# A graph kernel's edge loop: rows of a source tile padded to 128 instead of 256, and its source one-hots compared as 16-bit integers

## The chip, the cores and the metric

One core of a Trainium2 chip runs the whole program. The metric is device time in microseconds of one execution; the profile of one execution gives the time of each engine: TensorE (PE, with its weight loads PEld), VectorE (DVE), ScalarE (ACT), GpSimd (POOL) and SyncE (SP). A q behind an engine's name (PEldq, DVEq) marks instructions that the engine's sequencer runs itself, such as register arithmetic or the load of a value into a register.

## The reference

Four graph layers, each behind a layer norm and a relu, run on 3125 nodes of 64 features and 103125 directed edges. The change touches the fourth layer alone, which is, cut to what matters:

```python
x_i = node_attrs[source]; x_j = node_attrs[target]
z = jnp.concatenate([x_i, x_j, edge_attrs], axis=-1)
h = jax.nn.sigmoid(z @ W_f + b_f) * jax.nn.softplus(z @ W_s + b_s)
message = jax.ops.segment_sum(h, source, num_segments=node_attrs.shape[0])
```

Behind it a batch norm over the nodes gives the output.

## The kernel before

The nodes lie in 25 tiles of 128. While the first three layers run, POOL writes each edge's row (32 features, source, target: 34 words) into a table in device memory, `table_e`, sorted by the tile of its source: the rows of a tile are padded to a multiple of SPAN = 256, so that every span of 256 rows has one source tile. The padding rows have a source that no node has.

The fourth layer then walks over the table in fours: a four is four chunks of 128 edges. There are 214 fours. A four goes through these steps; `k` counts the four in a loop body that holds four of them:

- SP loads its 512 rows into one of four slots (`load`, L320).
- POOL gathers 128 rows of `table_q` (the target's projection) for each chunk: four indirect DMAs (`gather`, L393).
- DVE builds the four one-hots of the source's place in its tile, 128 edges by 128 places each (`source_rows`, L760), in two instructions of two chunks: the place numbers `lane` plus 128 times the span's tile (`tile_at`) are compared with the source, in float32.
- PE turns the one-hots and the edge rows (`turn`, L1189 and L1192), ACT copies them from PSUM.
- PE multiplies (`products`): L1204 with the edge weights, then for each chunk three products with the three bf16 parts of the source tile's projection, `p3` (L1207). Where this tile lies in `p3` depends on the edge table, so PE first loads the number of the tile from memory into a register: `group_tiles` (L249) reads it, checks its range, and gives the addresses of what follows.
- DVE adds the gathered rows (`add_rows`, L772), ACT and DVE compute the gate and the message (`logs`, `softplus`, `gate`, `message`).
- PE adds the message to the sums of the source tile (`scatter`, L1218, three products for each chunk), whose place in PSUM again depends on the tile: `group_tiles` is called once more.

Each engine runs its own program in order, and semaphores tie them. PE's order, with `products` two and `turn` three fours ahead of `scatter`, is written out by hand:

```python
            with pe.Fori(0, whole) as i:
                for k in range(4):
                    products(i, k + 2)
                    turn(i, k + 3)
                    scatter(i, k)
```

DVE's body is `source_rows(i, k + 2)`, `softplus(i, k)`, `add_rows(i, k + 1)`, `message(i, k)`. Ahead of the loop a matmul counts for each span the tiles that have begun (L1175), and DVE makes `tile_of` and `tile_at` from it (L747, L748).

Of the kernel before, what the change touches and what calls it, by code (L numbers as in the profile page):

```python
# [6 lines left out]
FEAT = 64  # L7
N_EDGES = 103125
P = 128
# [27 lines left out]
SPAN = 256  # L37
FOURS = -(-((N_EDGES + TILES * (SPAN - 1)) // SPAN) // 2)
SPANS = 2 * FOURS
# [14 lines left out]
def gnn_program(nc, x, src_cols, dst_cols, dst_rows, src_lines, edges, e16, sage_wl, sage_bl, sage_wr, sage_we,  # L54
# [7 lines left out]
    with ExitStack() as ctx:  # L62
# [12 lines left out]
        def views(base, wanted, limit):  # L75
            found, at = {}, 0
            for name, words, dt in wanted:
# [55 lines left out]
                  for b in range(2))  # L133
# [3 lines left out]
        M = views(adj, [("p3", TILES * 3 * FEAT, bf16), ("lane", P, f32),  # L137
                        ("lane_i", P, i32), ("pay", 4 * 4 * PAYLOAD, f32), ("gq", 2 * 512, f32),
# [6 lines left out]

        pq = M["pq"].rearrange("p (t w) -> p t w", t=TILES)

# [66 lines left out]
        s_oh3 = sem("s_oh3"); s_tr = sem("s_tr"); s_ct = sem("s_ct"); s_z = sem("s_z"); s_add = sem("s_add")  # L214
# [32 lines left out]
        def group_tiles(eng, i, k):  # L247

            return [eng.value_load(M["tile_of"][0:1, ds(i * 8 + (2 * k + h), 1)], min_val=0, max_val=TILES - 1)  # L249
                    for h in range(2)]  # L250
# [13 lines left out]
        def _(sp):  # L264
# [50 lines left out]
            spans = table_e[0:TABLE, :].rearrange("(s r c) w -> r s (c w)", r=P, c=2)  # L315

            def load(i, k):
                sp.wait_ge(s_tr, i * 4 + (k + 1))
                sp.wait_ge(s_add, i * 4 + (k + 1))
                sp.dma_start(pay(k).bitcast(i32).rearrange("p (s w) -> p s w", s=2),  # L320
                             spans[:, ds(i * 8 + 2 * k, 2), :]).then_inc(s_pay[k], 16)
# [13 lines left out]
        def _(pool):  # L335
# [47 lines left out]
            g.iota(M["lane_i"], pattern=[[1, P]], base=0, channel_multiplier=0)  # L383
# [16 lines left out]
            gather(FOURS // 4, 0)  # L400
            gather(FOURS // 4, 1)

        @block.vector
        def _(v):
# [342 lines left out]
            dve.tensor_scalar(M["tile_of"][0:1, :], bank(5, SPANS)[0:1, :], -1.0, None, ALU.add)  # L747
            link(dve.tensor_scalar(M["tile_at"], bank(5, SPANS), -1.0, float(P), ALU.add, ALU.mult))  # L748
            dve.tensor_copy(M["lane"], M["lane_i"])
# [57 lines left out]
            with v.Fori(0, FOURS // 4) as i:  # L807
# [5 lines left out]
            softplus(FOURS // 4, 0)  # L813
            add_rows(FOURS // 4, 1)
            message(FOURS // 4, 0)
            softplus(FOURS // 4, 1)
            message(FOURS // 4, 1)
# [19 lines left out]
        def _(act):  # L837
# [132 lines left out]
            with act.Fori(0, FOURS // 4) as i:  # L970
# [4 lines left out]
            gate(FOURS // 4, 0)  # L975
            logs(FOURS // 4, 1)
            gate(FOURS // 4, 1)
# [4 lines left out]
        def _(pe):  # L982
# [192 lines left out]
            mm(bank(5, SPANS), ones[0:TILES, :], M["reached"][0:TILES, :], start=True, stop=True).then_inc(s_reached, 1)  # L1175
# [6 lines left out]
            def turn(i, k):  # L1182

                slot = k % 4
                pe.wait_ge(s_oh3, i * 4 + (k + 1))
                if k >= 1:
                    pe.wait_ge(s_ct, i * 4 + k)
                for c in range(4):
                    mm(bank(5)[:, P * c:P * (c + 1)], M["oh"][:, 512 * slot + P * c:512 * slot + P * (c + 1)],  # L1189
                       ident16[:, :], start=True, stop=True)  # L1190
                for h in range(2):
                    last = nc.tensor.transpose(bank(6)[0:2 * PAYLOAD, P * h:P * (h + 1)],  # L1192
                                               pay(slot)[:, 2 * PAYLOAD * h:2 * PAYLOAD * (h + 1)], ident[:, :])
                last.then_inc(s_tr, 1)

            def products(i, k):
# [4 lines left out]
                for c in range(4):  # L1201
# [10 lines left out]
            def scatter(i, k):  # L1212
# [83 lines left out]
```

## Time and profile before

| | |
|---|---|
| median of 3 runs | 2444.13 us (2442.55 to 2450.78) |
| profiled execution, own time | 2440.36 us |
| its span in the trace | 2438.6 us |
| busy in the span: PE, DVE, POOL, ACT | 1820.5, 1695.7, 1762.6, 1188.3 us |
| first scatter of the edge loop to its last | 1262.07 to 2396.78 us |

The span is counted from the first instruction in the trace, and all times in the views are from there. The fourth layer's edge loop is the second half of the execution. Busy time counts neither register instructions nor waits, so an engine can be occupied without being busy.

### The profile page before, as it was taken

The numbers are of one execution on the slowest core, as the hardware profiler recorded it, in microseconds if no ns is written. First come the engines' busy times: TensorE is split into PE (matmuls) and PEld (weight loads), VectorE is DVE, ScalarE is ACT, GpSimd is POOL, SyncE is SP. The second block draws the span as 40 slices with busy tenths as digits, with TensorE's granted clock in tenths as the row PEclk, the third lists the DMA queues.
The fourth block names the chain that finished last, engine by engine and source line by source line (L and its number), as shares of the span: only waits on it lengthen the run. The fifth ranks groups of instructions, "written<-read, shape, count | busy, mean of one in ns | idle before, by whom it ended". The sixth has DMA issues, their size and how long they took to land.

```text
span 2438.6 us, 50345 instructions
## 1 busy us (share of the span) xinstructions
PE 1820.5 (75%) x12761; PEld 1238.5 (51%) x12841; DVE 1695.7 (70%) x4038; ACT 1188.3 (49%) x2039; POOL 1762.6 (72%) x1731
## 2 busy tenths in 40 slices
PE   1630888888886989999867777777777778777775
PEld 0620444444443555555545556565555556555554
DVE  9999877778776355112367777777777777777764
ACT  3103887878884101000145555555555555555551
POOL 1687777777777777777757777777777777777770
PEclk8555999999998999999857777677777776777765
DMA  8011111111111111111122222222222222222252
GB/s 277 26 38 48 23 24 26 28 26 25 29 25 41 28 28 29 29 27 30 26 64 63 61 62 64 61 63 61 64 62 63 62 62 64 63 61 63 62 55 21
DMA packets 148582, 123.95 MB, mean 51 GB/s; under 512 B 95379, under 2 KB 133507, under 8 KB 148488
## 3 DMA queue, kind: packets, MB, share of 16 engines
q0 software_dynamic: 55184, 73.72, 12.5%
q1 hardware_dynamic: 90088, 48.41, 7.7%
q10 hardware_dynamic: 3216, 0.82, 0.1%
q14 instruction: 66, 0.54, 0.1%
q8 instruction: 28, 0.46, 0.1%
HBM read 91.45 MB, written 31.37 MB: 50 GB/s over the span
## 4 chain that ended last, share of the span: by engine, by line
PE 35%; issue 22%; DVE 18%; POOL 16%; DVEq 6%; DMA 2%; ACT 1%; POOLq 0%; ACTq 0%
POOL adj L393 16%; PE ps L1026 7%; PE ps L1060 6%; PE ps L1065 6%; PE ps L1204 5%; PE ps L1207 3%; DVEq L228 3%; DVE arena L582 3%; DMA adj<-table_q,adj 2%; DVE adj L522 2%; DVE adj L524 1%; PE ps L1106 1%; DVE adj L772 1%; PE ps L1105 1%; PE ps L1189 1%
## 5 line engine op out<-in xcount | busy, mean ns | idle before, releaser
L393 POOL DMA_INDIRECT adj<-table_q,adj x856 | 869.3, 1016 | 299.9 <-issue 266.3
L362 POOL DMA_INDIRECT table_e<-payload,edge_at x806 | 833.2, 1034 | 305.9 <-issue 245.4
L1026 PE MATMUL ps<-arena 128*128 128x288 bf16 (+1 forms) x1911 | 432.1, 353 | 179.3 <-DVE arena L582 153.9
L1204 PE MATMUL ps<-adj 68*128 68x256 f32 x856 | 397.7, 557 | 202.5 <-issue 116.4
L1026 PEld LDWEIGHTS ps<-arena 128*128 128x128 bf16 x1960 | 210.6, 141 | 370.7 <-DVE arena L582 222.7
L1207 PEld LDWEIGHTS ps<-adj 128*128 128x128 bf16 x2568 | 252.7, 127 | 110.3 <-issue 61.7
L772 DVE TENSOR_TENSOR adj<-ps,adj 128x512 f32<-128x512 f32 x214 | 147.9, 691 | 225.8 <-PE ps L1207 140.9
L1207 PE MATMUL ps<-adj 128*128 x2568 | 298.2, 273 | 0.0
L1204 PEld LDWEIGHTS ps<-adj 68*128 68x128 f32 x856 | 173.6, 252 | 231.8 <-issue 212.8
L582 DVE TENSOR_SCALAR arena<-arena 128x800 bf16<-128x800 int16 x588 | 242.4, 442 | 67.4 <-PE ps L1026 42.5
L947 ACT CAST adj<-ps 128x512 bf16<-128x512 f32 x214 | 124.0, 580 | 201.2 <-PE ps L1192 200.9
L965 ACT ACTIVATE adj<-adj 128x256 f32<-128x256 f32 x214 | 89.1, 416 | 256.5 <-DVE adj L785 256.5
L877 ACT ACTIVATE arena<-arena 128x800 bf16<-128x800 int16 x196 | 188.8, 963 | 31.8 <-PE ps L1026 14.9
L1218 PE MATMUL ps<-adj 128*128 128x64 bf16 x2568 | 147.9, 220 | 73.4 <-issue 66.0
L760 DVE SCALAR_TENSOR_TENSOR adj<-adj 128x256 bf16<-128x256 f32 x428 | 188.0, 481 | 10.7 <-issue 10.2
L1218 PEld LDWEIGHTS ps<-adj 128*128 128x128 bf16 x2568 | 134.9, 118 | 114.0 <-issue 104.0
L1060 PE MATMUL ps<-adj,arena 128*128 128x512 bf16 (+1 forms) x846 | 169.9, 356 | 21.6 <-DVE arena L656 19.9
L1065 PE MATMUL ps<-adj,arena 128*65 128x512 bf16 (+1 forms) x875 | 174.8, 353 | 5.9 <-DVE arena L659 5.8
L880 ACT ACTIVATE arena<-arena 128x800 bf16<-128x800 bf16 x196 | 170.7, 871 | 6.2
L676 DVE TENSOR_TENSOR arena<-ps,scale 128x256 f32<-128x256 f32 (+1 forms) x35 | 13.9, 396 | 214.3 <-PE ps L1106 213.9
L955 ACT ACTIVATE adj<-adj 128x512 f32<-128x512 f32 x214 | 135.7, 634 | 30.6 <-DVE adj L772 29.7
L913 ACT COPY arena<-ps 128x512 f32<-128x512 f32 (+1 forms) x35 | 18.6, 531 | 257.2 <-PE ps L1065 257.2
(225 smaller groups left out, 2816.1 us busy)
## 6 DMA issues: line engine op xcount, KB each, us to landing
table_e<-arena SPq DMA_DIRECT2D x1, 14552.0 KB, 48.6
adj<-table_e SPq DMA_DIRECT2D x214, 68.0 KB
payload<-in_edges SPq DMA_DIRECT2D x62, 221.0 KB, 2.5
adj<-table_q,adj POOLq DMA_INDIRECT x856
table_e<-payload,edge_at POOLq DMA_INDIRECT x806
table_q<-adj SPq DMA_DIRECT2D x5, 320.0 KB, 2.3
arena<-in_x ACTq DMA_DIRECT2D x1, 800.0 KB, 5.6
out_x<-arena SPq DMA_DIRECT2D x1, 768.0 KB
```

Source lines behind the costliest of these rows:

```text
L362: g.indirect_dma_start(out=table_e, out_offset=bass.IndirectOffsetOnAxis(ap=at, axis=0), in_=payload[:, b, c, :], in_offset=None).then_inc ...
L393: g.indirect_dma_start(out=pair_of("gq", k % 2, 512)[:, P * c:P * (c + 1)], out_offset=None, in_=table_q, in_offset=bass.IndirectOffsetOnA ...
L582: dve.tensor_scalar(oh_mv[:, k % RING, :], B["iota"], B["key_mv"][:, chunk_of(first, c)], None, ALU.is_equal).then_inc(s_oh, 1)
L760: last = dve.scalar_tensor_tensor(M["oh"][:, 512 * (k % 4) + 256 * h:512 * (k % 4) + 256 * (h + 1)].rearrange("p (c n) -> p c n", c=2), M[ ...
L772: dve.tensor_tensor(pair_of("z", b, 512), bank(4 + 3 * b), pair_of("gq", b, 512), ALU.add).then_inc(s_add, 1)
L877: a.activation(far[:, q, :], B["iota"], ACT.Abs, scale=-1.0, bias=B["key_mv"][:, chunk_of(first, c)]).then_inc(s_far, 1)
L1026: last = mm(adj_acc[b][:, lo:lo + n], low, oh_mv[:, slot, lo:lo + n], start=start, stop=False)
L1060: mm(bank((GROUPS * l + g) % 2, cols(g)), y12[:, l % 2, k, :], A3[:, k, 512 * g:512 * g + cols(g)], start=(k == 0), stop=(k == TILES - 1))
L1065: last = mm(bank(2 + (GROUPS * l + g) % 2)[0:65, 0:cols(g)], y3[:, l % 2, k, 0:65], A3[:, k, 512 * g:512 * g + cols(g)], start=(k == 0), s ...
L1204: mm(bank(4 + 3 * b)[:, P * c:P * (c + 2)], pair_of("et", b, 2 * P)[0:2 * PAYLOAD, P * (c // 2):P * (c // 2 + 1)], w_edge, start=True, sto ...
L1207: last = mm(o, pair_of("oht", b, 512)[:, P * c:P * (c + 1)], M["p3"][:, ds(tiles[c // 2] * (3 * P) + P * part, P)], start=False, stop=(c % ...
L1218: last = mm(ps[:, ds(tiles[c // 2] * FEAT, FEAT)], M["oh"][:, 512 * slot + P * c:512 * slot + P * (c + 1)], pair_of(part, b, 256)[:, FEAT ...
```

## The change

SPAN falls to 128: the rows of each tile are padded to a multiple of 128, there are 208 fours in place of 214, and each chunk of a four has a source tile of its own, so that `group_tiles` loads four values where it loaded two. The one-hots are made by a subtraction (the source less 128 times the tile, 4 columns, as int16) and one comparison of 512 columns in 16-bit integers, in which the four chunks lie innermost: PE then reads each chunk's one-hot with a step of four elements. The spans number 832 and no longer fit one PSUM bank, so what is computed for them ahead of the loop is done in two pieces.

```diff
-SPAN = 256
-FOURS = -(-((N_EDGES + TILES * (SPAN - 1)) // SPAN) // 2)
-SPANS = 2 * FOURS
+SPAN = 128
+FOURS = -(-((N_EDGES + TILES * (SPAN - 1)) // SPAN) // 4)
+SPANS = 4 * FOURS
...
-            return [eng.value_load(M["tile_of"][0:1, ds(i * 8 + (2 * k + h), 1)], min_val=0, max_val=TILES - 1)
-                    for h in range(2)]
+            return [eng.value_load(M["tile_of"][0:1, ds(i * 16 + (4 * k + c), 1)], min_val=0, max_val=TILES - 1)
+                    for c in range(4)]
...
-            spans = table_e[0:TABLE, :].rearrange("(s r c) w -> r s (c w)", r=P, c=2)
+            spans = table_e[0:TABLE, :].rearrange("(s r) w -> r s w", r=P)
...
-            g.iota(M["lane_i"], pattern=[[1, P]], base=0, channel_multiplier=0)
+            g.iota(lanes, pattern=[[1, P], [0, 4]], base=0, channel_multiplier=0)
...
-            dve.tensor_scalar(M["tile_of"][0:1, :], bank(5, SPANS)[0:1, :], -1.0, None, ALU.add)
-            link(dve.tensor_scalar(M["tile_at"], bank(5, SPANS), -1.0, float(P), ALU.add, ALU.mult))
-            dve.tensor_copy(M["lane"], M["lane_i"])
+            for lo in range(0, SPANS, 512):
+                n = min(512, SPANS - lo)
+                counted = bank(5 + lo // 512, n)
+                dve.tensor_scalar(M["tile_of"][0:1, lo:lo + n], counted[0:1, :], -1.0, None, ALU.add)
+                link(dve.tensor_scalar(M["tile_at"][:, lo:lo + n], counted, -1.0, float(P), ALU.add, ALU.mult))
...
-                big = [P, 2, P]
-                for h in range(2):
-                    last = dve.scalar_tensor_tensor(
-                        M["oh"][:, 512 * (k % 4) + 256 * h:512 * (k % 4) + 256 * (h + 1)].rearrange("p (c n) -> p c n", c=2),
-                        M["lane"].unsqueeze(1).broadcast_to(big), M["tile_at"][:, ds(i * 8 + (2 * k + h), 1)],
-                        pay_of(k % 4).bitcast(i32)[:, 2 * h:2 * h + 2, EDGE_F:EDGE_F + 1].broadcast_to(big),
-                        ALU.add, ALU.is_equal)
-                last.then_inc(s_oh3, 1)
+                b = k % 2
+                dve.tensor_tensor(keys[:, b, :], pay_of(k % 4).bitcast(i32)[:, :, EDGE_F],
+                                  M["tile_at"][:, ds(i * 16 + 4 * k, 4)], ALU.subtract).then_inc(s_key, 1)
+                v.wait_ge(s_key, i * 4 + (k + 1))
+                dve.tensor_tensor(oh4[:, k % 4, :, :], lanes, keys[:, b, :].unsqueeze(1).broadcast_to([P, P, 4]),
+                                  ALU.is_equal).then_inc(s_oh3, 1)
...
                     for part in range(3):
                         last = mm(o, pair_of("oht", b, 512)[:, P * c:P * (c + 1)],
-                                  M["p3"][:, ds(tiles[c // 2] * (3 * P) + P * part, P)], start=False,
+                                  M["p3"][:, ds(tiles[c] * (3 * P) + P * part, P)], start=False,
                                   stop=(c % 2 == 1 and part == 2))
...
-                        last = mm(ps[:, ds(tiles[c // 2] * FEAT, FEAT)], M["oh"][:, 512 * slot + P * c:512 * slot + P * (c + 1)],
+                        last = mm(ps[:, ds(tiles[c] * FEAT, FEAT)], oh4[:, slot, :, c],
                                   pair_of(part, b, 256)[:, FEAT * c:FEAT * (c + 1)], start=False, stop=False)
```

On PE, in the loop body, between the `scatter` of one four (L1218, L1232 after the change) and the `products` of another (L1204, L1218 after): before, these rows stand there. An ISA row is register arithmetic of the sequencer, TENSOR_LOAD the load of one tile number.

```order
L1218 ISA
L1218 MATMUL ps<-adj 128x64 x6
L1218 ISA
L1218 MATMUL ps<-adj 128x64 x6
L249 ISA
L249 TENSOR_LOAD adj
L249 ISA x3
L249 TENSOR_LOAD adj
L249 ISA x2
L1200 REGISTER_ALU
L1204 MATMUL ps<-adj 128x256
```

At the same place of the changed kernel, from the last products of `scatter` on:

```order
L1232 MATMUL ps<-adj 128x64 x3
L253 ISA
L253 TENSOR_LOAD adj
L253 ISA x3
L253 TENSOR_LOAD adj
L253 ISA x3
L253 TENSOR_LOAD adj
L253 ISA x3
L253 TENSOR_LOAD adj
L253 ISA x2
L1214 REGISTER_ALU
L1218 MATMUL ps<-adj 128x256
```

Four loads stand there in place of two, each with its register arithmetic behind it; the same holds ahead of each `scatter`. In a loop body of four fours there are 32 loads where there were 16, 48 rows of register arithmetic within `products` where there were 24, and 16 within `scatter` where there were 8.

On DVE, the rows of `source_rows` between `message` (L802, L806 after) and `softplus` (L783, L787 after) of the loop body are, before:

```order
L802 TENSOR_TENSOR adj<-adj 128x256
L757 REGISTER_ALU
L760 ISA
L760 SCALAR_TENSOR_TENSOR adj<-adj 128x256
L760 ISA
L760 SCALAR_TENSOR_TENSOR adj<-adj 128x256
L783 SCALAR_TENSOR_TENSOR adj<-adj 128x256
```

and in the changed kernel:

```order
L806 TENSOR_TENSOR adj<-adj 128x256
L763 REGISTER_ALU
L765 ISA
L765 TENSOR_TENSOR adj<-adj 128x4
L768 TENSOR_TENSOR adj<-adj 128x512
L787 SCALAR_TENSOR_TENSOR adj<-adj 128x256
```

The two comparisons of 256 columns have become a subtraction of 4 columns and a comparison of 512, at the same place of DVE's program.

## Rows read from the trace of the kernel before

**Rows 1.** Two stretches: busy of PE, PEld, DVE, ACT, POOL; granted clock; DMA.

```profile
1813.60:1817.60 4.00, 3.94 (x22) 3.18 (x23) 2.54 (x7) 1.06 (x3) 3.09 (x4) 0.50 0.27 71
1300.00:2340.00 1040.00, 779.06 (x6663) 609.39 (x6661) 794.32 (x1958) 594.70 (x1176) 789.87 (x784) 0.73 0.24 62
```

**Rows 2.** PE's timeline: the loop's first and last scatter (start, length in us).

```profile
1262.07 0.85 PE L1218 MATMUL ps<-adj 128*128 128x64 bf16 x12
...
2396.78 0.82 PE L1218 MATMUL ps<-adj 128*128 128x64 bf16 x12 [2.53 <-DVE adj L802]
```

**Rows 3.** Groups by line, 1300 to 2340 us: busy us, mean ns, idle before.

```profile
L393 POOL DMA_INDIRECT adj<-table_q,adj x784 | 791.7, 1010 | 250.4 <-issue 243.1 <-DVE adj L772 7.3
L1204 PE MATMUL ps<-adj 68*128 68x256 f32 x783 | 360.5, 553 | 185.1 <-issue 106.5 <-ACT adj L948 66.0 <-DVE adj L772 12.5
L760 DVE SCALAR_TENSOR_TENSOR adj<-adj 128x256 bf16<-128x256 f32 x392 | 172.2, 481 | 9.8 <-issue 9.5
L772 DVE TENSOR_TENSOR adj<-ps,adj 128x512 f32<-128x512 f32 x196 | 135.4, 691 | 194.1 <-PE ps L1207 128.4 <-DMA adj<-table_q,adj 65.3
```

**Rows 4.** Who waited for whom, 1300 to 2340 us: total us, times, longest.

```profile
PEld ps L1204 <- issue: 195.5, 183, 1.9
...
PEld ps L1189 <- DVE adj L760: 20.0, 38, 1.4
```

**Rows 5.** Line L249 over the whole run: durations in ns, minimum, median, maximum.

```profile
L249 PEldq FUSED_REGOPS  x1428: 46/151/151, 1245.2 to 2394.6; - x179
L249 PEldq TENSOR_LOAD <-adj x856: 294/300/321, 1244.8 to 2394.2; - x172
L249 PEldq SEQ_ASSERT  x856: 18/18/18, 1245.4 to 2394.8; - x172
```

**Rows 6.** Line L249 from 1812 to 1813 us: the starts of two loads.

```profile
L249 PEldq FUSED_REGOPS  x3: 46/51/151, 1812.0 to 1812.8; - x3
L249 PEldq TENSOR_LOAD <-adj x2: 300/308/315, 1812.1 to 1812.9; - x2
```

**Rows 7.** Register arithmetic in products (1813 to 1814.45 us) and in scatter (1811.5 to 1812.9).

```profile
L1207 PEldq FUSED_REGOPS  x6: 46/46/46, 1813.7 to 1814.3; - x6
...
L1218 PEldq FUSED_REGOPS  x2: 46/46/46, 1811.8 to 1811.9; - x2
```

**Rows 8.** Timeline of PE's weight loads: scatter (L1218) and products (L1204), two times.

```profile
1811.85 0.67 PEld L1218 LDWEIGHTS ps<-adj 128*128 128x128 bf16 x12 [0.79 <-issue]
1813.65 0.50 PEld L1204 LDWEIGHTS ps<-adj 68*128 68x128 f32 x2 [1.14 <-issue]
...
1817.55 0.90 PEld L1218 LDWEIGHTS ps<-adj 128*128 128x128 bf16 x12
1818.98 0.50 PEld L1204 LDWEIGHTS ps<-adj 68*128 68x128 f32 x2 [0.53 <-issue]
```

**Rows 9.** PE's timeline of one products, from its start to the next scatter.

```profile
1813.66 1.22 PE L1204 MATMUL ps<-adj 68*128 68x256 f32 x2 [0.98 <-issue]
...
1815.31 1.17 PE L1204 MATMUL ps<-adj 68*128 68x256 f32 x2
1816.27 0.85 PE L1207 MATMUL ps<-adj 128*128 x6
...
1817.77 0.85 PE L1218 MATMUL ps<-adj 128*128 128x64 bf16 x12
```

**Rows 10.** An int16 comparison of 1024 columns on DVE in an earlier stage (ns).

```profile
L576 DVE TENSOR_TENSOR arena<-arena x83: 691/693/697, 300.0 to 737.4; 128x1024 bf16<-128x1024 int16 x83
```

**Rows 11.** Timeline ahead of the edge loop: the work on the spans.

```profile
1231.86 1.79 PE L1175 MATMUL ps<-adj,ones 25*128 25x428 f32 x2 [1.72 <-DVE adj L742]
1237.65 0.58 DVE L748 TENSOR_SCALAR adj<-ps 128x428 f32<-128x428 f32 x1
1238.26 0.23 DVE L749 CAST adj<-adj 128x128 f32<-128x128 int32 x1
1240.14 3.49 DVE L751 TENSOR_TENSOR adj<-adj 128x3200 bf16<-128x3200 f32 x1 [1.65 <-ACT adj L939]
```

More of the change, by code:

```diff
@@ L36 @@
 SEEN_BIG = 512.0
-SPAN = 256
-FOURS = -(-((N_EDGES + TILES * (SPAN - 1)) // SPAN) // 2)
-SPANS = 2 * FOURS
+SPAN = 128
+FOURS = -(-((N_EDGES + TILES * (SPAN - 1)) // SPAN) // 4)
+SPANS = 4 * FOURS
+WHOLE = (FOURS - 2) // 4
 TABLE = SPANS * SPAN
@@ L135, in gnn_program @@
         t3 = L["t3"].rearrange("p (s n) -> p s n", s=2)
-        M = views(adj, [("p3", TILES * 3 * FEAT, bf16), ("lane", P, f32),
-                        ("lane_i", P, i32), ("pay", 4 * 4 * PAYLOAD, f32), ("gq", 2 * 512, f32),
+        M = views(adj, [("p3", TILES * 3 * FEAT, bf16), ("lane", 2 * P, i16),
+                        ("key", 4, i16), ("pay", 4 * 4 * PAYLOAD, f32), ("gq", 2 * 512, f32),
                         ("oh", 4 * 256, bf16), ("oht", 2 * 256, bf16), ("et", 4 * P, f32), ("w_edge", 2 * P, f32), ("z", 2 * 512, f32),
@@ L146, in gnn_program @@
         pq = M["pq"].rearrange("p (t w) -> p t w", t=TILES)
+        lanes = M["lane"].rearrange("p (n c) -> p n c", c=4)
+        keys = M["key"].rearrange("p (b c) -> p b c", b=2)
+        oh4 = M["oh"].rearrange("p (s n c) -> p s n c", s=4, c=4)
         w_edge = M["w_edge"][0:2 * PAYLOAD, :]
@@ L213, in gnn_program @@
         s_pay = [sem(f"s_pay{b}") for b in range(4)]; s_g = [sem(f"s_g{b}") for b in range(2)]
-        s_oh3 = sem("s_oh3"); s_tr = sem("s_tr"); s_ct = sem("s_ct"); s_z = sem("s_z"); s_add = sem("s_add")
+        s_key = sem("s_key"); s_oh3 = sem("s_oh3"); s_tr = sem("s_tr"); s_ct = sem("s_ct"); s_z = sem("s_z"); s_add = sem("s_add")
         s_ab = sem("s_ab"); s_ex = sem("s_ex"); s_ln = sem("s_ln"); s_ga = sem("s_ga"); s_gt = sem("s_gt")
@@ L319, in load @@
                 sp.wait_ge(s_add, i * 4 + (k + 1))
-                sp.dma_start(pay(k).bitcast(i32).rearrange("p (s w) -> p s w", s=2),
-                             spans[:, ds(i * 8 + 2 * k, 2), :]).then_inc(s_pay[k], 16)
+                sp.dma_start(pay(k).bitcast(i32).rearrange("p (s w) -> p s w", s=4),
+                             spans[:, ds(i * 16 + 4 * k, 4), :]).then_inc(s_pay[k], 16)
             with sp.Fori(0, FOURS // 4) as i:
@@ L399, in _ @@
                     gather(i, k)
-            gather(FOURS // 4, 0)
-            gather(FOURS // 4, 1)
+            for k in range(FOURS % 4):
+                gather(FOURS // 4, k)
         @block.vector
@@ L806, in _ @@
             add_rows(0, 0)
-            with v.Fori(0, FOURS // 4) as i:
+            with v.Fori(0, WHOLE) as i:
                 for k in range(4):
@@ L812, in _ @@
                     message(i, k)
[L813 to L817, printed above, removed]
+            left = FOURS - 4 * WHOLE
+            for k in range(left):
+                if k + 2 < left:
+                    source_rows(WHOLE, k + 2)
+                softplus(WHOLE, k)
+                if k + 1 < left:
+                    add_rows(WHOLE, k + 1)
+                message(WHOLE, k)
             link(dve.tensor_tensor(xs, xs, hs, ALU.add))
@@ L969, in _ @@
             logs(0, 0)
-            with act.Fori(0, FOURS // 4) as i:
+            with act.Fori(0, WHOLE) as i:
                 for k in range(4):
@@ L974, in _ @@
                     logs(i, k + 1)
-            gate(FOURS // 4, 0)
-            logs(FOURS // 4, 1)
-            gate(FOURS // 4, 1)
+            left = FOURS - 4 * WHOLE
+            for k in range(left):
+                gate(WHOLE, k)
+                if k + 2 < left:
+                    turned(WHOLE, k + 2)
+                if k + 1 < left:
+                    logs(WHOLE, k + 1)
             act.wait_ge(s_bnv, 1)
@@ L1174, in _ @@
             pe.wait_ge(s_reach, 1)
-            mm(bank(5, SPANS), ones[0:TILES, :], M["reached"][0:TILES, :], start=True, stop=True).then_inc(s_reached, 1)
+            for lo in range(0, SPANS, 512):
+                n = min(512, SPANS - lo)
+                last = mm(bank(5 + lo // 512, n), ones[0:TILES, :], M["reached"][0:TILES, lo:lo + n], start=True, stop=True)
+            last.then_inc(s_reached, 1)
             pe.wait_ge(s_p3, 1)
@@ L1188, in turn @@
                 for c in range(4):
-                    mm(bank(5)[:, P * c:P * (c + 1)], M["oh"][:, 512 * slot + P * c:512 * slot + P * (c + 1)],
+                    mm(bank(5)[:, P * c:P * (c + 1)], oh4[:, slot, :, c],
                        ident16[:, :], start=True, stop=True)
```

## The prediction

> **What bounds the kernel now.** I read the stretch of the edge loop first, then its groups by line, then who waited for whom, and last the single line that PE's sequencer runs most.
>
> The loop's first scatter starts at 1262.07 us and its last, the 214th, at 2396.78 us [rows 2]: 1134.71 us for 213 cycles, 5.33 us for a four. Everything else in the profiled execution (2440.36 us, 4 us below the median of the runs) is 1305.65 us. In the middle of the loop POOL is busy for 790 of 1040 us, DVE for 794, PE for 779 [rows 1]: no engine is full by this count, so the idle times decide. POOL's gathers last 1.01 us each and have 250.4 us of idle time ahead of 784 of them, 0.32 us each, nearly all of it "issue", its own sequencer between two of them [rows 3]. Four gathers so take 5.2 to 5.3 us, and that is the cycle. POOL bounds the loop, though not by much.
>
> PE is next. Its weight loads of products wait 195.5 us for "issue" [rows 4], which is PE's sequencer at work on something that is no matmul. What it is stands in the rows of L249: 856 loads of a tile number, four for each four, 300 ns each, with register arithmetic of 46 to 151 ns behind and ahead of them and a range test of 18 ns [rows 5]. The durations of one load and its company sum to 0.30 + 0.15 + 0.02 + 0.05 = 0.52 us, but the next load starts 0.8 us after the one before, and its leading register operation likewise [rows 6]: the gaps between sequencer instructions count as well. I take 0.75 us for a load with a leading operation and 0.65 for one without it.
>
> Where these loads lie matters. Scatter starts at 1811.85 and its twelve weight loads take 0.67 us; products starts only at 1813.65, after 1.14 us of idle array, and in the next cycle at 1818.98 after 1817.55 [rows 8]. Those 1.43 to 1.80 us are the two loads and the small operations around them, in the open. The two loads ahead of the next scatter are covered: from 1813.66 to 1817.77 the array works through products and turn without a gap [rows 9].
>
> **The change, part by part.** *Two more loads ahead of products and two more ahead of scatter.* The program order shows 32 loads in a loop body of four fours where 16 stood, 23 of them with a leading operation; so 8 for each four at (23 x 0.75 + 9 x 0.65) / 32 = 0.72 us, 5.8 us. *More register arithmetic.* In products 12 operations in place of 6; six of them start within 0.6 us, 0.12 us apart [rows 7], together 1.5 us. In scatter 4 in place of 2, 0.1 us apart to the precision of the row [rows 7]; I take 0.13, together 0.5 us. *What else the sequencer does in a four* (waits, loop end, addresses) I estimate at 0.4 us, as five or six such small operations. The sum is 5.8 + 1.5 + 0.5 + 0.4 = 8.2 us. The same sum for the kernel before is 4 x 0.72 + 6 x 0.12 + 2 x 0.13 + 0.4 = 4.3 us: it fits under 5.33, so today PE's sequencer has a microsecond to spare. After the change it needs 8.2 us where POOL needs 5.3, and it becomes the bound.
>
> Can the matmuls lengthen it? At the lower clock (granted 0.50, 1.2 GHz) [rows 1] products and turn take 4.1 us of array time [rows 9]. In the same stretch the sequencer will need 1.9 us for products and 2.9 us for four loads, 4.8 us: the array is done earlier. Should the sequencer be held until the second half of products is under way (1816.27 less 1813.66 is 2.6 us [rows 9], in place of 1.9), the cycle grows by 0.7 us. I add 0.15 us for part of that: **8.35 us**; the bounds are 8.2 and 8.9 from this, and 7.6 when a load is priced at 0.65 throughout.
>
> At this place a rule of the skill speaks for another outcome. The row shows the array idle for 1.14 us ahead of 1813.65 while the loads run [rows 8]. The Trainium skill, Advanced Engine Details and Errata, section Sequencer and Instruction Queues, has it that a sequencer executes control instructions itself and that "other engine instructions can be read & queued while ucode executes". By that the loads would lie beside queued matmuls, and the sum would be that of an unchanged cycle, 2408 us in place of 3037. The trace agrees as far as the matmuls were queued ahead of the load (no gap at 1817.55); those behind it need its result, and there it does not.
>
> *Fewer fours.* 208 in place of 214, 207 cycles. The table is 2.8% smaller; whatever bounds a cycle, this is 2.8% of the loop.
>
> *The one-hots.* Two comparisons of 481 ns go [rows 3], 0.96 us. The new comparison has 512 columns; the nearest row has 1024 in 693 ns [rows 10], so between half of it and all of it, 0.35 to 0.69 us, and I take 0.4, as the type and the broadcast are the same. The subtraction of four columns lies between nothing and the 0.23 us of a cast of 128 columns [rows 11]; with the wait behind it I take 0.2. DVE gains 0.1 to 0.6 us a four. It gains nothing for the time: only 20.0 us of PE's weight loads wait for these one-hots [rows 4], and with a cycle of 8.35 us DVE, about 4 us busy, waits for PE. If DVE were the bound this would be worth some 0.4 x 208 = 80 us; it is not.
>
> *PE reads one-hots with a step of four elements.* A dearer weight load is hidden by the sequencer; were it not, 16 weight loads a four at a few tens of ns would add 0.4 us.
>
> *The slot load* moves the same bytes per row in pieces half as long. It is issued some fours ahead, and the longer cycle gives it more room; I count nothing. It would show as DVE waiting for the slot.
>
> *Ahead of the loop* the count of spans goes from 428 to 832 columns: at most 1.8 us more on PE and about 1 us on DVE, less the cast that is dropped [rows 11]. DVE then waits 1.65 us for ACT anyway before L751 [rows 11]. I count nothing; at worst it costs 1 us. Filling the pipeline costs two more loads in each of the first three products: 0 to 6 us, I take 3.
>
> **The sum.** 1305.65 + 207 x 8.35 + 3 = **3037 us**, 600 us over the kernel before. It is made against the profiled execution; the median of the runs stood 4 us above that one, which changes nothing at this size.
>
> **The rivals.**
> *The loads are hidden, POOL stays the bound.* Then only the six fours count: 2440 - 6 x 5.33 = 2408 us, faster. It is one mechanism, the price of a load on PE's sequencer, and decides below (5.24 - 2.4) / 8 = 0.35 us each. For it speaks the load's own 300 ns; against it the 0.8 us from start to start [rows 6] and the idle array [rows 8]. 3 in 100. The skill's rule above would be this case.
> *A load costs what its instructions last*, 0.52 us, the gaps overlapping when four stand in a row: the cycle is 8 x 0.52 + 2.4 + 0.15 = 6.7 us, and the time 2696 us. Against it speaks that two in a row do not overlap today. 5 in 100 up to 2890 us.
> *The array falls behind.* The longer cycle leaves PE idler, the clock stays at its lower level, and the loads for scatter begin only when products and turn are done: 4.1 us of array time, 2.9 for the loads, 3.4 from scatter to products make 10.4 us, and 3460 us. Against it speaks that scatter followed turn without a gap at the lower clock [rows 9]. 8 in 100 for anything above 3150 us.
>
> **How the numbers follow.** My forecast, a cycle of 7.6 to 8.9 us set by PE's sequencer, has 83 in 100. 1305.65 + 207 x 7.64 + 3 gives 2890, with 8.90 it gives 3150: this is the range. The remaining 1 in 100 is for something that takes the gain and the loss together. A measurement of this kernel can tell about 0.3% from no change; faster has 0.03, within it 0.01, slower 0.96.
>
> **What would show it.** Right: 1664 loads on the changed L249, about 0.75 us from start to start; products starting 3 to 3.5 us after scatter; a chain of waits in which PE's "issue" leads; POOL with some 3 us of idle time for each four that now ends on a wait for DVE; 8.2 to 8.9 us from scatter to scatter; a granted clock in the loop below today's 0.73; the comparison at 0.35 to 0.5 us. Wrong: gathers that follow each other with 0.3 us between them, or an array without a gap ahead of products. What would break the sum is a load that costs less in a row of four than in a row of two.

## The result, and the profile after

The changed kernel took 3020.74 us (median of 4 runs, 3019.74 to 3021.20), the kernel before 2443.34 us on the same chip (4 runs, 2436.92 to 2450.78). The ratio is 1.2365, with a 95% interval of 1.2342 to 1.2388: slower by 577 us. The profiled execution of the changed kernel spans 3019.0 us.

First the page: the clock granted to PE in 40 slices of the span, in tenths, and the chain that ended last, by engine.

```profile
PEclk7558999999899999555555555555555555555555
...
PE 53%; issue 28%; DVE 12%; DVEq 5%; ACT 2%; DMA 0%; ACTq 0%
```

Over a quarter of the chain is "issue", time in which an engine waited for nothing that the profile shows. From slice 17 on, where the edge loop lies, the clock stands near half of its full level: 1.2 GHz for most of the time. In the loop alone, 2000 to 2018 us, the same chain by line has "issue" ahead of all:

```profile
by line: issue 51.1%; PE ps L1218 24.2%; PE ps L1221 14.2%; PE ps L1206 4.8%; PE ps L1203 4.7%; PE ps L1232 4.6%; ACT adj L955 2.1%; ACT adj L954 0.2%
```

Then PE's timeline, the loop's first and last scatter (start, length), which answer to [rows 2]:

```profile
1264.55 0.82 PE L1232 MATMUL ps<-adj 128*128 128x64 bf16 x12 [0.82 <-issue]
...
2977.81 0.83 PE L1232 MATMUL ps<-adj 128*128 128x64 bf16 x12 [2.29 <-issue]
```

That is 1713.26 us for 207 cycles, 8.28 us for a four where 5.33 stood. Outside the loop there remain 3020.77 (this execution's own time) - 1713.26 = 1307.5 us, where it was 1305.65. The loss lies in the cycle.

The windows view of the loop's middle (busy of PE, PEld, DVE, ACT, POOL; granted clock; DMA) and the groups by line of the same stretch (busy us, mean ns | idle before) answer to [rows 1, 3]:

```profile
1300.00:2900.00 1600.00, 970.83 (x6528) 721.62 (x6528) 726.18 (x1920) 586.62 (x1153) 753.86 (x769) 0.57 0.16 40
```

```profile
L397 POOL DMA_INDIRECT adj<-table_q,adj x769 | 755.2, 982 | 846.4 <-DVE adj L776 648.1 <-issue 198.3
...
L1218 PEld LDWEIGHTS ps<-adj 68*128 68x128 f32 x768 | 199.3, 319 | 579.5 <-issue 579.5
...
L776 DVE TENSOR_TENSOR adj<-ps,adj 128x512 f32<-128x512 f32 x192 | 132.8, 692 | 782.4 <-PE ps L1221 782.4
...
L768 DVE TENSOR_TENSOR adj<-adj 128x512 bf16<-128x512 int16 x192 | 81.6, 425 | 6.6
...
L765 DVE TENSOR_TENSOR adj<-adj 128x4 int16<-128x4 int32 x192 | 30.3, 158 | 8.5 <-issue 8.5
```

POOL now has idle time, 846 of 1600 us, and 648 of it, 3.4 us a four, end on a wait for DVE. It waits for DVE's addition of rows (L776), which waits for PE's products (L1221), and products' weight loads (L1218) wait for "issue": 579.5 us over 192 fours, 3.0 us each, where it was 195.5 us in 196 fours [rows 4]. Read from the end to the cause, it is one chain. The line of the tile loads, over the whole run (ns, minimum, median, maximum), points to the cause; it answers to [rows 5]:

```profile
L253 PEldq FUSED_REGOPS  x2837: 46/151/151, 1246.4 to 2977.4; - x190
L253 PEldq TENSOR_LOAD <-adj x1664: 294/300/318, 1246.0 to 2977.1; - x185
L253 PEldq SEQ_ASSERT  x1664: 18/18/18, 1246.6 to 2977.6; - x185
```

A load lasts as long as before; there are 1664 where 856 stood. What one costs is its step: the time from its start, or from that of the register operation that leads it, to the start of what follows it. The same line from 2003.6 to 2006.7 us, four loads in a row:

```profile
L253 PEldq TENSOR_LOAD <-adj x4: 297/301/308, 2003.8 to 2006.0; - x4
```

That is three steps of 0.73 us, to the precision of the row. Averaged over the single starts from 1300 to 2900 us, the step is 0.76 us for the 1103 loads with a leading operation and 0.65 us for the 432 without one. In the timeline of PE's weight loads, two fours, the wait stands where the prediction put it; compare [rows 8]:

```profile
2001.95 0.50 PEld L1218 LDWEIGHTS ps<-adj 68*128 68x128 f32 x2 [2.85 <-issue]
...
2006.87 0.67 PEld L1232 LDWEIGHTS ps<-adj 128*128 128x128 bf16 x12 [1.06 <-issue]
2010.41 0.50 PEld L1218 LDWEIGHTS ps<-adj 68*128 68x128 f32 x2 [2.86 <-issue]
...
2014.78 0.67 PEld L1232 LDWEIGHTS ps<-adj 128*128 128x128 bf16 x12 [0.51 <-issue]
```

Scatter (L1232) starts at 2006.87, products (L1218) 3.54 us later: 0.67 us of scatter's weight loads and 2.86 us in which no weight load runs. And POOL's timeline, where one gather in four waits:

```profile
2006.92 0.94 POOL L397 DMA_INDIRECT adj<-table_q,adj  x1 [3.58 <-DVE adj L776]
2008.17 0.95 POOL L397 DMA_INDIRECT adj<-table_q,adj  x1 [0.30 <-issue]
...
2015.49 0.94 POOL L397 DMA_INDIRECT adj<-table_q,adj  x1 [3.63 <-DVE adj L776]
```

### The profile page after: what moved, and what is told of

Read it like the earlier page. It is cut to its first block, busy times and chain, and to the rows that moved or that the text cites. A ratio compares the mean times of both kernels' runs of the same rounds, so it can differ in the third digit from the quotient of the medians.

```text
span 3019.0 us, 54126 instructions
## 1 busy us (share of the span) xinstructions
PE 2016.2 (67%) x12559; PEld 1349.9 (45%) x12639; DVE 1616.4 (54%) x3979; ACT 1173.2 (39%) x2003; POOL 1721.5 (57%) x1707
## 4 chain that ended last, share of the span: by engine, by line
PE 53%; issue 28%; DVE 12%; DVEq 5%; ACT 2%; DMA 0%; ACTq 0%
PE ps L1218 15%; PE ps L1221 9%; PE ps L1037 6%; PE ps L1071 5%; PE ps L1076 5%; PE ps L1232 4%; PE ps L1203 3%; PE ps L1206 3%; DVEq L232 2%; DVE arena L586 2%; DVE adj L526 2%; DVE adj L528 1%; ACT adj L955 1%; PE ps L1117 1%; PE ps L1116 1%
## 5 line engine op out<-in xcount | busy, mean ns | idle before, releaser
L397 POOL DMA_INDIRECT adj<-table_q,adj x832 | 822.3, 988 | 918.3 <-DVE adj L776 689.1
L1218 PE MATMUL ps<-adj 68*128 68x256 f32 x832 | 490.6, 693 | 591.7 <-issue 588.8
L776 DVE TENSOR_TENSOR adj<-ps,adj 128x512 f32<-128x512 f32 x208 | 143.9, 692 | 841.7 <-PE ps L1221 841.7
L1218 PEld LDWEIGHTS ps<-adj 68*128 68x128 f32 x832 | 215.8, 319 | 621.9 <-issue 619.1
L1221 PEld LDWEIGHTS ps<-adj 128*128 128x128 bf16 x2496 | 301.9, 150 | 150.6 <-issue 113.2
L1221 PE MATMUL ps<-adj 128*128 x2496 | 351.7, 313 | 0.0
L1232 PE MATMUL ps<-adj 128*128 128x64 bf16 x2496 | 163.2, 232 | 87.8 <-issue 81.2
L1232 PEld LDWEIGHTS ps<-adj 128*128 128x128 bf16 x2496 | 133.9, 126 | 177.3 <-issue 177.3
L962 ACT ACTIVATE adj<-adj 128x512 f32<-128x512 f32 x208 | 132.5, 637 | 3.4 <-DVE adj L776 3.4
L966 ACT ACTIVATE adj<-adj 128x512 f32<-128x512 f32 x208 | 130.9, 629 | 6.6
L964 ACT ACTIVATE adj<-adj 128x512 f32<-128x512 f32 x208 | 130.9, 629 | 6.6
L1203 PE MATMUL ps<-ident,adj 128*128 128x128 bf16 x832 | 131.9, 314 | 0.0
```

What stands on the lines that cost most here:

```text
L397: g.indirect_dma_start(out=pair_of("gq", k % 2, 512)[:, P * c:P * (c + 1)], out_offset=None, in_=table_q, in_offset=bass.IndirectOffsetOnA ...
L1203: mm(bank(5)[:, P * c:P * (c + 1)], oh4[:, slot, :, c], ident16[:, :], start=True, stop=True)
L1218: mm(bank(4 + 3 * b)[:, P * c:P * (c + 2)], pair_of("et", b, 2 * P)[0:2 * PAYLOAD, P * (c // 2):P * (c // 2 + 1)], w_edge, start=True, sto ...
L1221: last = mm(o, pair_of("oht", b, 512)[:, P * c:P * (c + 1)], M["p3"][:, ds(tiles[c] * (3 * P) + P * part, P)], start=False, stop=(c % 2 == ...
L1232: last = mm(ps[:, ds(tiles[c] * FEAT, FEAT)], oh4[:, slot, :, c], pair_of(part, b, 256)[:, FEAT * c:FEAT * (c + 1)], start=False, stop=False)
```

## The experiments

The theory: PE's sequencer bounds the changed loop, because it works through eight loads of a tile number for each four, one after another. The rivals: the longer cycle comes from the one-hots or from PE's strided read of them; or from the array at its lower clock.

### Two loads for each group instead of four

```diff
-            return [eng.value_load(M["tile_of"][0:1, ds(i * 16 + (4 * k + c), 1)], min_val=0, max_val=TILES - 1)
-                    for c in range(4)]
+            found = [eng.value_load(M["tile_of"][0:1, ds(i * 16 + (4 * k + c), 1)], min_val=0, max_val=TILES - 1)
+                     for c in (0, 2)]
+            return [found[0], found[0], found[1], found[1]]
```

> The changed kernel with two loads of a tile number in each group in place of four; the second and fourth chunk of a four take the tile of the chunk ahead of them, so chunks at a tile's border go to the wrong tile. Theory (PE's sequencer sets the cycle, by the loads and the register arithmetic behind them): the sequencer's sum falls to 4.3 us, POOL is the bound again, 5.2 to 5.35 us from scatter to scatter, 2390 to 2415 us, POOL's idle time between gathers back at 0.3 us. Rival (the one-hots read with a step of four, the slot load in half-size pieces or the wait behind the subtraction cost the time): still above 2900 us. Rival (the array at its lower clock sets the cycle): the cycle stays above 7 us, as no matmul is left out.

2395.0 us (one run; the kernel before 2443.52 us on that chip). Everything else of the change is in it: the one-hots, PE's strided read of them and the slot load in smaller pieces. POOL's gathers, 1300 to 2300 us, follow each other again:

```profile
L398 POOL DMA_INDIRECT adj<-table_q,adj x758 | 757.2, 999 | 243.8 <-issue 236.2 <-DVE adj L777 7.6
```

From the first scatter (1259.53) to the last (2351.40) it is 5.27 us for a four. The whole loss is in the two more loads ahead of products and of scatter, with the register arithmetic that hangs on them: this kernel has half of that too, 1248 operations in products (L1222) where the changed kernel has 2496 (L1221).

### The new one-hots alone, in the kernel before

The two comparisons are replaced as the change does it, with spans of 256 and two loads.

```diff
...
+                dve.tensor_tensor(keys[:, b, :].rearrange("p (h c) -> p h c", h=2),
+                                  pay_of(k % 4).bitcast(i32)[:, :, EDGE_F].rearrange("p (h c) -> p h c", h=2),
+                                  M["tile_at"][:, ds(i * 8 + 2 * k, 2)].unsqueeze(2).broadcast_to([P, 2, 2]),
+                                  ALU.subtract).then_inc(s_key, 1)
+                v.wait_ge(s_key, i * 4 + (k + 1))
+                dve.tensor_tensor(oh4[:, k % 4, :, :], lanes, keys[:, b, :].unsqueeze(1).broadcast_to([P, P, 4]),
+                                  ALU.is_equal).then_inc(s_oh3, 1)
...
```

> The kernel before with the new one-hots alone: subtraction, one 16-bit comparison, chunk innermost; spans of 256, two tiles a four. Theory (POOL bounds the loop, DVE is off the path): 2425 to 2450 us, a cycle of 5.25 to 5.35 us, the comparison at 0.43 us. Rival (the one-hots cost the time of the change): 2900 us or more. Rival (DVE and POOL hinder each other, and the cheaper comparison frees POOL): gathers shorter by some 0.03 us each, 2400 to 2420 us.

2432.03 us (4 runs, 2429.30 to 2436.97), ratio 0.9945 (0.9928 to 0.9961): half a per cent faster than the kernel before. By line, 1300 to 2340 us:

```profile
L396 POOL DMA_INDIRECT adj<-table_q,adj x788 | 788.4, 1001 | 253.4 <-issue 245.4 <-DVE adj L774 7.9
...
L766 DVE TENSOR_TENSOR adj<-adj 128x512 bf16<-128x512 int16 x197 | 83.7, 425 | 6.8
```

A gather takes 1001 ns where it took 1010 [rows 3], and the cycle 5.30 us where it took 5.33. The new one-hots cost nothing; the loss lies elsewhere in the change.

### Four loads alone, in the kernel before

Each group's two numbers are loaded twice, and products and scatter compute an address for each chunk, as in the changed kernel; nothing else changes.

```diff
-            return [eng.value_load(M["tile_of"][0:1, ds(i * 8 + (2 * k + h), 1)], min_val=0, max_val=TILES - 1)
-                    for h in range(2)]
+            return [eng.value_load(M["tile_of"][0:1, ds(i * 8 + (2 * k + c // 2), 1)], min_val=0, max_val=TILES - 1)
+                    for c in range(4)]
...
```

> The kernel before with four loads in each group, one for each chunk, two of them of the same span's tile; nothing else is changed. Theory (PE's sequencer sets the cycle): 8.1 to 8.4 us a four for 214 fours, 3030 to 3100 us, slower than the changed kernel by its six more fours. Rival (spans of 128 and what comes with them cost the time, not the loads): 2440 us as before. Rival (a load costs only its own 0.3 us and hides): below 2500 us.

3007.86 us (one run), 7.98 us for a four (1264.14 to 2964.51, 213 cycles): a little below the expectation. A number that is loaded twice has the same address, so the second load needs no leading operation: 11 of them in a loop body where the changed kernel has 23. At the 0.1 us between the two prices of a load that is 12 x 0.1 / 4 = 0.3 us a four, and 8.28 - 0.3 = 7.98. So the loads alone, with their register arithmetic, cost 564 us; the change cost 577.

### The loads without their range test

The changed kernel, with the test behind each load left out.

```diff
-            return [eng.value_load(M["tile_of"][0:1, ds(i * 16 + (4 * k + c), 1)], min_val=0, max_val=TILES - 1)
+            return [nc.s_assert_within(eng.value_load(M["tile_of"][0:1, ds(i * 16 + (4 * k + c), 1)]), 0, TILES - 1,
+                                       skip_runtime_bounds_check_because="a span's tile is one of the tiles")
```

> The changed kernel without the range test behind each load: one load and at most one operation ahead of it, in place of a load and three; still eight loads a four and all arithmetic of products and scatter. Theory (the sum of the sequencer's instructions): a load falls from 0.72 to about 0.44 us, the cycle from 8.28 to 6.0 us, 2520 to 2570 us. If loads that follow each other overlap: POOL's 5.3 us, 2400 to 2420 us. Rival (the reading of memory is the cost, not the instructions around it): less than 0.5 us a cycle, above 2900 us.

2542.45 us (one run). The line of the loads has as many of them and no test:

```profile
L253 PEldq TENSOR_LOAD <-adj x1664: 294/299/319, 1245.0 to 2496.7; - x185
L253 PEldq FUSED_REGOPS  x1173: 46/46/46, 1253.3 to 2476.6; - x196
```

The cycle is 5.99 us (1259.12 to 2498.59): (8.28 - 5.99) / 8 = 0.286 us for each test gone. The test's two instructions, of 151 and 18 ns, cost this much with their gaps. PE's array works through the same matmuls in both, so it isn't the bound.

### The same, in the kernel before

```diff
-            return [eng.value_load(M["tile_of"][0:1, ds(i * 8 + (2 * k + h), 1)], min_val=0, max_val=TILES - 1)
+            return [nc.s_assert_within(eng.value_load(M["tile_of"][0:1, ds(i * 8 + (2 * k + h), 1)]), 0, TILES - 1,
+                                       skip_runtime_bounds_check_because="a span's tile is one of the tiles")
```

> The kernel before without the range test behind its loads, nothing else. Theory (POOL bounds the loop before the change, PE's sequencer has a microsecond to spare): 1.1 us a four less on PE's sequencer and hardly any time, 2425 to 2445 us. Rival (PE's sequencer bounds the kernel before as well): up to 1 us a four, 2230 to 2350 us.

2449.69 us (10 runs), ratio 1.0021 (1.0011 to 1.0030): nothing gained. The waits, 1300 to 2340 us (turn is L1190 here, products L1205), against [rows 4]:

```profile
PEld ps L1190 <- DVE adj L761: 119.5, 104, 3.5
...
PEld ps L1205 <- issue: 64.5, 90, 1.2
```

Products' wait for the sequencer falls from 195.5 to 64.5 us, and the turn's wait for the one-hots rises from 20.0 to 119.5 us. The sequencer was not the bound before; what it saves, PE waits for elsewhere.

### Tiles kept from products for their scatter

In a loop body, scatter of k = 2 and 3 takes the registers that products of k = 0 and 1 loaded: 24 loads where 32 stood. Once with the range test, once without.

```diff
-                    products(i, k + 2)
+                    kept[k + 2] = products(i, k + 2)
                     turn(i, k + 3)
-                    scatter(i, k)
+                    scatter(i, k, kept.get(k))
...
```

With the test:

> The changed kernel with 24 loads a body in place of 32, each with its range test. Theory (the sum): 8 loads of 0.64 us less in a body, 1.28 us a four, a cycle of 7.0 us, 2740 to 2770 us. Rival (only the loads ahead of products count, as those ahead of scatter lie beside matmuls): the cycle stays above 7.8 us, 2920 us or more.

2849.13 us (one run), 7.44 us for a four. Without it:

> The changed kernel without the range test, and with two of four scatters in a loop body taking the tile numbers that products loaded in the same body: 24 loads a body in place of 32. Theory (the sum of the sequencer's instructions): 8 loads of 0.36 us less than without the range test alone, 0.7 us a four, so 5.3 us where POOL needs 5.27; a cycle of 5.3 to 5.45 us, 2400 to 2430 us, faster than the kernel before by its six fewer fours. Rival (something else of the change holds the array, which the range test only hid): the cycle stays above 5.8 us, 2500 us or more.

2484.90 us (4 runs, 2475.84 to 2491.46), ratio 1.0177 (1.0152 to 1.0202), 5.67 us for a four. Both missed: of the 1.28 us that two loads fewer a four were expected to save with the test, 0.83 came. PE's timeline of the run with the test shows why:

```profile
1811.13 0.83 PE L1233 MATMUL ps<-adj 128*128 128x64 bf16 x12 [0.61 <-issue]
1814.64 1.22 PE L1218 MATMUL ps<-adj 68*128 68x256 f32 x2 [2.69 <-issue]
...
1818.74 0.85 PE L1233 MATMUL ps<-adj 128*128 128x64 bf16 x12
...
1821.05 1.22 PE L1218 MATMUL ps<-adj 68*128 68x256 f32 x2 [1.46 <-issue]
```

From products at 1814.64 no load lies ahead of scatter, yet scatter starts 4.1 us later, without a gap: it waits for the array. I had counted these loads as if they lay in the open, while they lie beside the array's work. Part of the gain comes back in the next wait, 1.46 us in place of 2.7, since the sequencer has passed the queued scatter and begun the next loads. The rest is time in which the sequencer is held. Its four register operations for the scatter at 1818.74, and for the one at 1811.13, which has loads of its own (windows 1816 to 1818.7 and 1810.9 to 1811.6 us):

```profile
L1233 PEldq FUSED_REGOPS  x4: 46/46/46, 1816.3 to 1817.6; - x4
...
L1233 PEldq FUSED_REGOPS  x4: 46/46/46, 1811.0 to 1811.4; - x4
```

They start over 1.3 us in place of 0.4, with no semaphore between them. If each of the two such scatters in a body is held by these 0.9 us, that is 0.45 us a four, what is missing of the 1.28.

### Scatter's loads in the open

To test that, the changed kernel with its 32 loads, those of scatter written ahead of products.

```diff
+                    first = group_tiles(pe, i, k)
                     products(i, k + 2)
                     turn(i, k + 3)
-                    scatter(i, k)
+                    scatter(i, k, first)
...
```

> The changed kernel with the four loads of scatter written ahead of products instead of behind turn: the same 32 loads in a loop body, the same matmuls, only the place differs. If the place decides (a load behind turn lies beside the array's work, a load ahead of products lies in the open): scatter to products 3.66 + 2.9 = 6.6 us, then the array alone, 2.4 us at the full clock to 4.1 us at the lower one: a cycle of 9.0 to 10.7 us, 3170 to 3520 us. If only the sum of the sequencer's work counts: 8.3 us and 3020 us, as the changed kernel.

3225.15 us (one run), 9.26 us for a four (1265.62 to 3181.57): the place decides. It came out near the low end. PE's timeline, and the line of the loads from 2010 to 2017.4 us:

```profile
2008.03 1.22 PE L1218 MATMUL ps<-adj 68*128 68x256 f32 x2 [4.98 <-issue]
...
2012.13 0.85 PE L1231 MATMUL ps<-adj 128*128 128x64 bf16 x12
2017.45 1.22 PE L1218 MATMUL ps<-adj 68*128 68x256 f32 x2 [4.47 <-issue]
```

```profile
L253 PEldq TENSOR_LOAD <-adj x8: 297/300/307, 2011.4 to 2016.7; - x8
```

The array is at work without a gap from 2008.03 to the end of scatter, 4.1 us to its start, and has nothing for 4.47 us. The eight loads begin at 2011.4, while the scatter behind which they stand in the program ends at 2012.98 (2012.13 and its 0.85): the sequencer is 1.6 us ahead of the array. It could have been further ahead, but it was held. Its register operations for this scatter, and for one of the changed kernel (windows 2009.85 to 2011.2 and 2006.7 to 2007.25 us):

```profile
L1231 PEldq FUSED_REGOPS  x4: 46/46/46, 2009.9 to 2011.0; - x4
...
L1232 PEldq FUSED_REGOPS  x4: 46/46/46, 2006.8 to 2007.2; - x4
```

In the changed kernel scatter's loads keep the sequencer back until the array has nearly caught up. Here, and with the kept tiles, it reaches scatter while the array is still at products, and it gets through only as the array goes on. What holds it there no row names.

### The next products' loads behind turn

The kernel with kept tiles and no test; in three of the four fours of a body, the loads for the next products are moved to behind the turn, ahead of scatter.

```diff
+                    if k < 3:
+                        kept[k + 3] = group_tiles(pe, i, k + 3)
                     scatter(i, k, kept.get(k))
...
```

> The kernel with kept tiles and without the range test (e5_kept_untested, 24 loads in a loop body, 5.67 us and 2485 us), with the loads of the next products written behind turn, ahead of scatter, in three of the four fours. If the place decides: scatter to products falls to about 0.7 us in those three and stays at 2.2 in the fourth, and the cycle to 5.25 to 5.5 us (POOL's gathers are the floor), 2395 to 2445 us. If only the sum counts: unchanged, 5.67 us and 2485 us.

2502.80 us (4 runs, 2500.52 to 2508.90), ratio 1.0236 (1.0219 to 1.0254), 5.79 us for a four: missed, and no gain over the kernel it came from. The timeline of PE's weight loads (turn L1207, scatter L1234, products L1219):

```profile
1913.32 0.30 PEld L1219 LDWEIGHTS ps<-adj 68*128 68x128 f32 x2 [0.94 <-issue]
...
1915.27 0.17 PEld L1207 LDWEIGHTS ps<-ident,adj 128*68 128x68 f32 x2
1919.05 0.67 PEld L1234 LDWEIGHTS ps<-adj 128*128 128x128 bf16 x12 [3.60 <-issue]
1919.64 0.53 PEld L1219 LDWEIGHTS ps<-adj 68*128 68x128 f32 x2
```

The move does what it should for products (0.6 us after scatter at 1919.05), but in two fours of the body (k = 0 and 1) eight loads now stand behind a single turn, the next products' and scatter's own, and scatter waits, here 3.60 us. Over the loop (1300 to 2400 us) that is 94 waits, one in every second four:

```profile
PEld ps L1234 <- issue: 233.4, 94, 3.6
```

Each turn gives cover for its own loads only, and what exceeds it is in the open.

### Each number loaded once, four behind each turn

The changed kernel with 16 registers that carry a tile number from its load to its scatter, past the end of the loop body: 16 loads in a body, without the range test.

```diff
+        tile_regs = [nc.tensor.alloc_register(f"tile{n}") for n in range(16)]
...
+            for c in range(4):
+                eng.reg_load(tile_regs[4 * (k % 4) + c], M["tile_of"][0:1, ds(i * 16 + (4 * k + c), 1)])
...
                     products(i, k + 2)
                     turn(i, k + 3)
+                    group_tiles(pe, i, k + 3)
                     scatter(i, k)
...
```

> The changed kernel with each tile number loaded once, behind turn, for the products that follow the next scatter, and carried in one of 16 registers until its own scatter: 16 loads in a loop body of four fours in place of 32, four behind each turn, without a range test. Scatter to products should fall to about 0.7 us; from products on the sequencer needs 1.8 + 4 x 0.42 + 0.3 = 3.8 us and the array 2.4 to 4.1 us: PE's cycle is 4.5 to 4.8 us, below POOL's 5.25. POOL bounds again: 5.25 to 5.3 us and 2390 to 2405 us, about 2% faster than the kernel before and 1.5% faster than the new one-hots alone. If the array's wait for the next scatter's data takes the place of the loads, as it did with eight loads behind one turn: 5.5 to 5.8 us, 2445 to 2510 us.

2398.91 us (4 runs, 2397.65 to 2403.34), ratio 0.9817 (0.9801 to 0.9834): 1.8% under the kernel before, with the padding of the change, and the fastest of these kernels that load the tile of every chunk. The kernel before had not gained from leaving out its test (2449.69 us above). By line, 1300 to 2300 us:

```profile
L404 POOL DMA_INDIRECT adj<-table_q,adj x758 | 757.6, 999 | 243.7 <-issue 240.9 <-DVE adj L783 2.7
...
L783 DVE TENSOR_TENSOR adj<-ps,adj 128x512 f32<-128x512 f32 x189 | 130.8, 692 | 220.5 <-DMA adj<-table_q,adj 183.1 <-PE ps L1228 37.2
```

POOL's gathers follow each other again, 0.32 us apart, and DVE's addition of rows waits mostly for the gathered rows (183 of 220 us) and no longer for PE. The cycle is 5.27 us. With a range test behind each load:

```diff
                 eng.reg_load(tile_regs[4 * (k % 4) + c], M["tile_of"][0:1, ds(i * 16 + (4 * k + c), 1)])
+                nc.s_assert_within(eng.snap(tile_regs[4 * (k % 4) + c]), 0, TILES - 1)
```

> The same with the range test kept behind each load (0.29 us each, 1.14 us a four). If loads behind turn are covered only as far as the array works: 0.7 + 1.8 + 4 x 0.72 + 0.3 = 5.7 us at most, 5.3 us if the cover is whole: 2400 to 2485 us, slower than the version without the test by 0 to 85 us. If the place of a load doesn't matter and only the sum of the sequencer counts, it is the same as without the test plus 1.14 us a four less POOL's slack of 0.5: 5.9 us, 2525 us.

2527.12 us (4 runs, 2526.83 to 2529.01), ratio 1.0335 (1.0318 to 1.0353), 5.90 us for a four: above my range for the cover, and at the rival's number. PE's weight loads:

```profile
2006.58 0.67 PEld L1240 LDWEIGHTS ps<-adj 128*128 128x128 bf16 x12 [1.26 <-issue]
2007.24 0.50 PEld L1226 LDWEIGHTS ps<-adj 68*128 68x128 f32 x2
...
2012.32 0.58 PEld L1240 LDWEIGHTS ps<-adj 128*128 128x128 bf16 x12 [1.22 <-issue]
```

From products at 2007.24 to scatter at 2012.32 it is 5.1 us, where the array needs 4.1 at the most and scatter has waited 1.22. From start to start a load with this test took 0.79 us (mean of 694 with a leading operation), not 0.72, so the sequencer is the later of the two, and where it is, only its sum counts. The two readings don't exclude each other: PE's cycle is the time from scatter to products, in which the array gets nothing while loads run, and then the longer of what the array and what the sequencer has to do until scatter.

## Why the prediction was right, and which steps missed

**The price of a load.** Right. 0.75 us with a leading operation and 0.65 without were taken from two loads in a row and held for four in a row, where 0.76 and 0.65 were measured: 8.2 us were summed for the sequencer's work, and the cycle took 8.28. The rival with 0.52 us and the rival of hidden loads fell with that.

The Trainium skill's rule (Advanced Engine Details and Errata, section Sequencer and Instruction Queues: other engine instructions can be read and queued while the sequencer executes a control instruction) would have left the cycle unchanged. The trace agrees with it for matmuls that stand ahead of a load: in the changed kernel the four loads for scatter begin at 2003.8, while the array is busy with products and turn until 2006.3. It does not agree for matmuls behind a load. The prediction's reason for that, that they need the load's result, holds only for some of them: the first matmul of products (L1218), with the edge weights, takes no tile number, and it too starts only when all four loads are done, after 2.86 us without a weight load.

**Where the loads lie.** Products start 3.54 us after scatter in the rows above, and 3.0 us of waiting plus 0.67 us of scatter, 3.7 us, is the mean: 0.2 us above the 3 to 3.5 us that the prediction named. From products to scatter it is 4.92 and 4.37 us in the two fours shown, where 4.8 were worked out.

**The array at the lower clock.** Right: its 4.1 us from products through turn lie beside the sequencer's work, and no row shows that the lower clock costs the changed kernel anything. The margin is small: in the second four of the rows above the array waits less than 0.1 us between turn and scatter. The 0.15 us for the sequencer being held is not confirmed: sum and measurement differ by 0.08 us, less than the sum is worth. Its register operations for scatter start 0.13 us apart, as the prediction took them. Such holding did come in the runs in which scatter has no loads of its own right ahead of it, 0.45 us a four with the kept tiles.

**One-hots.** 425 ns (predicted 0.4 us) and 158 ns (0.2). "It gains nothing for the time" held in the changed kernel, whose bound is elsewhere. It failed for the kernel before, where the same edit gave 0.5%: the prediction had looked only at who waits for the one-hots, not at the gathers, which became 9 ns shorter each, 0.03 us of a cycle. That is 213 x 0.027 = 6 us, where the medians lie 11 us apart; for the rest no row was found. Nor does a run show why the gathers became shorter: they took 1019 ns without the range test, with the one-hots of the kernel before. PE's strided read costs no time that a run shows: scatter's weight loads took 125 ns on average in the run with the one-hots alone, where 117 stood, and the cycle did not grow.

**Fewer fours, work ahead of the loop, the filling.** 1307.5 us lay outside the loop, 1.9 us more than before; 3 were predicted, all for the filling. This can't be told apart: the first scatter started 2.5 us later, and 2.3 us later in the run with the one-hots alone, whose filling is unchanged.

**The sum.** The loads alone gave 564 us; 6 fours fewer take off 6 x 8.0 = 48 us, and the 12 leading operations that the pure repetition lacks add 207 x 0.3 = 62 us: 578 us against 577 measured. 3037 us were predicted; the 16 us between are the cycle, 8.35 in place of 8.28 us.

What the prediction did not say is that loads behind turn are free only as far as the array's work reaches, and that a sequencer which is done early is held there; my expectations for the kept tiles failed on it, and the carried tile numbers came from it.

## What to carry to other kernels

Where a matmul's address comes from a loaded register, count the loads with all that surrounds them as time of the engine's sequencer, from start to start, not by the length of the load. Then look where they stand: behind queued matmuls they are covered as long as the sequencer is through with them before the array is through with those matmuls; ahead of the matmuls that follow they leave the array idle. A finer granularity that saves 3% of the work can double such loads. Loading each number once, early, carrying it in registers and leaving out the range test turned 24% slower into 1.8% faster; with the range test it stayed 3.4% slower.

## What the runs showed of the hardware

- A range test of 151 and 18 ns behind a load costs 0.286 us of the sequencer (8.28 less 5.99 us, for eight).
- The sequencer runs ahead of the array by a limited amount: in the run with eight loads in the open it reached them 1.6 us before the end of the scatter ahead of them, and its four register operations for that scatter took 1.1 us from first start to last where the changed kernel needs 0.4.
- In the changed kernel the weight load of products' first matmul, which uses no tile number, still waits 2.85 us while the four loads ahead of it in the program run.
- The granted clock was 0.57 on average in the edge loop, between the levels of 1.2 and 2.4 GHz, while PE was busy for 971 of 1600 us; it was 0.73 with 779 of 1040 us before [rows 1]. PE's "busy" at the lower level says little of its load: the array waited for the sequencer in each four.
- A DVE operation of 512 16-bit columns took 425 ns, and four columns took 158 ns.
